# Message stage of a graph network: PE serves four of five blocks in groups 3 and 7, and VectorE makes the next step's hot matrices ahead of the addition to POOL's gathered rows

## What was changed

The number of PE's blocks becomes a list over the groups: four in groups 3 and 7, three in the others, so PE has 32 blocks and POOL 18. The L2 loop runs over 64 steps of 25 tiles; 54 of them carry a chunk of POOL's (`CHUNK_AT`), and in groups 3 and 7 the chunks sit on steps 0, 2 and 5 of eight. The sorting of 32 blocks in the weights passes follows a list of slots, `SORT_AT`, instead of three blocks to two groups. In a step of VectorE's L2 loop, `unit_hots` of the next step stands ahead of `arrive`.

```diff
-    PEG = 3
-    POG = GT - PEG
-    PE_BLOCKS = [g * GT + POG + i for g in range(GROUPS) for i in range(PEG)]
-    POOL_BLOCKS = [g * GT + i for g in range(GROUPS) for i in range(POG)]
+    PEG = [4 if g in (3, 7) else 3 for g in range(GROUPS)]
+    POG = [GT - n for n in PEG]
+    MOST = max(PEG)
+    PE_BLOCKS = [g * GT + POG[g] + i for g in range(GROUPS) for i in range(PEG[g])]
+    POOL_BLOCKS = [g * GT + i for g in range(GROUPS) for i in range(POG[g])]
     NPE, NPO = len(PE_BLOCKS), len(POOL_BLOCKS)
     CPB = TILES // CHUNK
-    CPG = POG * CPB
     NCH = NPO * CPB
     MSGS = 4
...
-    FROM = [(k * PEG * NPP + CPG // 2) // CPG for k in range(CPG + 1)]
-    SUBS = []
+    PER_STEP = HALF
+    CHUNK_AT, PLACE, SUBS = {}, {}, []
+    FIRST_STEP, CHUNKS_TO = [], []
     for g in range(GROUPS):
-        for k in range(CPG):
-            todo, now = (FROM[k], FROM[k + 1]), []
-            lo = todo[0]
-            while lo < todo[1]:
-                hi = min(todo[1], (lo // NPP + 1) * NPP, lo + 5)
-                now.append((g * PEG + lo // NPP, lo % NPP, (hi - 1) % NPP + 1))
-                lo = hi
+        FIRST_STEP.append(len(SUBS))
+        steps, ours = PEG[g] * NPP // PER_STEP, POG[g] * CPB
+        hosts = [m * steps // ours for m in range(ours)]
+        before_g = sum(POG[:g]) * CPB
+        for k in range(steps):
+            u = len(SUBS)
+            PLACE[u] = (k, g)
+            CHUNK_AT[u] = before_g + hosts.index(k) if k in hosts else None
+            now, lo = [], k * PER_STEP
+            while lo < (k + 1) * PER_STEP:
+                now.append((sum(PEG[:g]) + lo // NPP, lo % NPP, lo % NPP + 5))
+                lo += 5
             SUBS.append(now)
-    SUB_AT = [sum(len(now) for now in SUBS[:c]) for c in range(NCH + 1)]
+        CHUNKS_TO.append(before_g + ours)
+    NST = len(SUBS)
+    FIRST_STEP.append(NST)
+    for u in range(-2 * CPB, 0):
+        PLACE[u], CHUNK_AT[u] = (0, -1), u
+    for k in range(2 * CPB):
+        PLACE[NST + k], CHUNK_AT[NST + k] = (k, GROUPS), NCH + k
+    SORT_AT = [3 * b for b in range(20)] + [60, 63, 67, 70, 73, 77, 80, 83, 87, 90, 93, 97]
+    assert len(SORT_AT) == NPE and all(b - a >= 3 for a, b in zip(SORT_AT, SORT_AT[1:]))
+    SUB_AT = [sum(len(now) for now in SUBS[:u]) for u in range(NST + 1)]
...
 
-                for c in range(lo, hi):
+                for u in range(lo, hi):
+                    if 0 <= u + 2 < NST and CHUNK_AT[u] is None:
+                        load_unit(u + 2)
+                    if CHUNK_AT[u] is None:
+                        continue
+                    c = CHUNK_AT[u]
                     i = c // CPB + 2
...
             def load_unit(u):
 
...
-                for c in range(FIRST, NCH + NORM_STEP + 1):
-                    k, g = c % CPG, c // CPG
-                    units = len(SUBS[c]) if 0 <= c < NCH else 0
+                for u in range(FIRST, NST + NORM_STEP + 1):
+                    (k, g), c = PLACE[u], CHUNK_AT[u]
+                    units = len(SUBS[u]) if 0 <= u < NST else 0
                     if units:
-                        unit(c, 0)
-                    if 1 <= c <= NCH:
-                        collect_unit(c - 1, len(SUBS[c - 1]) - 1)
-                    if 0 <= c + 2 < NCH:
+                        unit(u, 0)
+                    if 1 <= u <= NST:
+                        collect_unit(u - 1, len(SUBS[u - 1]) - 1)
+                    if c is not None and 0 <= c + 2 < NCH:
                         spread(c + 2)
-                    if 0 <= c - 1 < NCH:
-                        collect(c - 1)
+                    last = CHUNK_AT[u - 1]
+                    if last is not None and 0 <= last < NCH:
+                        collect(last)
                     for n in range(1, units):
-                        unit(c, n)
-                        collect_unit(c, n - 1)
+                        unit(u, n)
+                        collect_unit(u, n - 1)
                     if g >= 1 and k == 0:
                         node_steps(L2, g - 1, "linear")[0]()
 
...
+                    sort_ranks(SORT_AT.index(slot - 2))
+                    sort_half(SORT_AT.index(slot - 2), 0)
+
             def weights_pass(k):
 
                 first = (L1A, L1B).index(k) * GROUPS
                 for g in range(GROUPS + 1):
-                    a = (first + g) // 2 * 3
-                    if g % 2 == 0 and a and (g < GROUPS or k == L1B):
-                        sort_half(a - 1, 1)
-                    if g % 2 == 0 and g < GROUPS:
-                        sort_runs(a)
...
 
-                for c in range(FIRST, NCH + NORM_STEP + 1):
-                    k, g = c % CPG, c // CPG
-                    i = (c + 2) // CPB
-                    if (c + 2) % CPB == 0 and 0 <= i < NPO:
-                        hot(i)
-                    if 0 <= c + 1 < NCH:
-                        local_keys(c + 1)
-                    if 0 <= c < NCH:
-                        unit_slot_hots(c)
-                    if 0 <= c + 1 < NCH:
-                        slots_of(c + 1)
-                    if 0 <= c < NCH:
-                        arrive(c)
-                    if c + 1 == 0:
+                for u in range(FIRST, NST + NORM_STEP + 1):
+                    (k, g), c = PLACE[u], CHUNK_AT[u]
+                    ahead = c + 1 if c is not None and 0 <= c + 1 < NCH else None
+                    if c is not None and (c + 2) % CPB == 0 and 0 <= c + 2 < NCH:
+                        hot((c + 2) // CPB)
+                    if ahead is not None:
+                        local_keys(ahead)
+                    if 0 <= u < NST:
+                        unit_slot_hots(u)
+                    if ahead is not None:
+                        slots_of(ahead)
+                    if u + 1 == 0:
                         dst_half(GROUPS - 1, "linear")
                         v.wait_ge(qparts_rdy, GT)
                         split_sources(0)
-                    if 0 <= c + 1 < NCH:
-                        unit_hots(c + 1)
-                    if c + 1 == 0:
+                    if 0 <= u + 1 < NST:
+                        unit_hots(u + 1)
+                    if u + 1 == 0:
                         split_sources(1)
                         v.wait_ge(tab_out, 16 * GROUPS)
                         v.wait_ge(qparts_rdy, GROUPS)
+                    if c is not None and 0 <= c < NCH:
+                        arrive(c)
```

More of the change, by code:

```diff
@@ L119, in build_program @@
     FIRST = -2
-    assert FROM[1] == HALF and TILES % CHUNK == 0 and RUN % 2 == 0 and 2 * HALF == NPP
+    assert TILES % CHUNK == 0 and RUN % 2 == 0 and 2 * HALF == NPP
     COUNTS, WEIGHTS = "counts", "weights"
@@ L310, in build_program @@
         assert P + HALF + P // 2 + 13 + P <= BLOCKS
-        EDGE_OF = [GT * g + POG + i for g in range(GROUPS) for i in range(PEG + 1)]
+        EDGE_OF = [GT * g + GT - MOST + i for g in range(GROUPS) for i in range(MOST + 1)]
         NB = len(EDGE_OF)
@@ L323, in build_program @@
         hist_f = total[0].rearrange("p j d -> p (j d)")[:, 0:2 * NB]
[L324 to L326 removed]
+        hist_n = in_room(b0row, 0, GROUPS * MOST)
+        hist_max = in_room(b0row, GROUPS * MOST, 1)
+        assert 2 * NB <= GT * D and GROUPS * MOST < D
         firsts = in_room(operand_room, 0, BLOCKS)
@@ L841, in run @@
                             first = (L1A, L1B).index(k) * GROUPS
-                            load_sort(first // 2 * 3 + 2)
-                            for g in range(1, GROUPS):
-                                load_a(k, g)
+                            for g in range(GROUPS):
+                                if g:
+                                    load_a(k, g)
                                 if k == L1A and g == 3:
                                     store_e()
-                                b = (first + g) // 2 * 3
-                                for b in (b + 3, b + 4) if g % 2 else (b + 2,):
-                                    if b < NPE:
+                                at = (first + g + 1) * GT
+                                for b in range(2, NPE):
+                                    if at <= SORT_AT[b] < at + GT or (at == GT and SORT_AT[b] < GT):
                                         load_sort(b)
-                                if k == L1B:
+                                if k == L1B and g:
                                     store_nodes(k, g - 1, mode)
@@ L993, in beside_weights @@
                 first = (L1A, L1B).index(k) * GROUPS
-                for g in range(GROUPS + 1):
-                    a = (first + g) // 2 * 3
[L996 to L999, removed]
+                for g in range(GROUPS):
+                    for b in range(GT):
+                        slot = (first + g) * GT + b
+                        if slot in SORT_AT:
+                            sort_values(SORT_AT.index(slot))
                     if g and k == L1B:
                         split_dst(g - 1)
-                    if g % 2 == 0 and g < GROUPS:
```

(38 more changed lines are left out.)

110 lines of the change are left out of this document (43 added, 67 removed).

## The program it belongs to

```python
def _L2_gnn_ref(h, e, src, dst, W1, b1, W2, b2):
    x = jnp.concatenate([h[src], h[dst], e], axis=1)
    m = jax.nn.relu(x @ W1 + b1) @ W2 + b2
    h_new = jax.ops.segment_sum(m, dst, num_segments=h.shape[0])
    return h_new
...
x = _layernorm(x + _L0_gnn_ref(x, src, dst, L0_gnn_W, L0_gnn_b), axis=-1)
x = _layernorm(x + _L1_gnn_ref(x, edge_weight, src, dst), axis=-1)
x = _layernorm(x + _L2_gnn_ref(x, edge_weight1, src, dst, L2_gnn_W1, L2_gnn_b1, L2_gnn_W2, L2_gnn_b2), axis=-1)
x = _layernorm(x + _L3_gnn_ref(x, edge_index, ...), axis=-1)
```

## The kernel as it stood

| what | before |
|---|---|
| time, median of 3 | 3670.21 us |
| profiled execution: its time | 3674.98 us |
| profiled execution: its span | 3673.2 us |
| PE busy | 3071.9 us (84%) |
| DVE busy | 2212.3 us (60%) |
| POOL busy | 1224.9 us (33%) |
| ACT busy | 1011.4 us (28%) |
| mean granted TensorE clock | 0.924 |
| HBM traffic over the span | 244 GB/s |

### Its profile

One profiled execution on the slowest core, in us unless ns is written; L12 is line 12 of the kernel. 1 busy time (PEld: TensorE's weight loads), 2 busy tenths in 40 slices (PEclk: granted clock), 3 DMA queues, 4 the chain that ended last, 5 costly groups with the idle time before them and its releaser, 6 DMA issues.

```text
span 3673.2 us, 127161 instructions
## 1 busy us (share of the span) xinstructions
PE 3071.9 (84%) x56384; PEld 2905.8 (79%) x56384; DVE 2212.3 (60%) x2894; ACT 1011.4 (28%) x2184; POOL 1224.9 (33%) x1252
## 2 busy tenths in 40 slices
PE   0777999999998788888888848887687777899998
PEld 0667999999998688888888847776676666799898
DVE  8985677677676776666777665565455555511122
ACT  0016777787776000000000012222121222200000
POOL 4588200000001111111111137777777676411100
PEclk9997999999998799999999969888798888999999
DMA  4315787788778699998888835444444444499797
GB/s 126 105 46 179 271 288 273 262 289 288 268 273 286 254 375 378 385 381 356 358 359 361 356 113 137 145 143 140 133 134 135 134 141 134 144 365 342 294 384 315
DMA packets 285690, 904.35 MB, mean 246 GB/s; under 512 B 97944, under 2 KB 162702, under 8 KB 256850
## 3 DMA queue, kind: packets, MB, share of 16 engines
q1 hardware_dynamic: 235802, 857.37, 60.7%
q0 software_dynamic: 35520, 36.44, 6.0%
q10 hardware_dynamic: 13832, 2.70, 0.4%
HBM read 644.17 MB, written 252.83 MB: 244 GB/s over the span
## 4 chain that ended last, share of the span: by engine, by line
issue 32%; PE 22%; DMA 15%; POOL 11%; DVE 11%; SPq 3%; POOLq 2%; DVEq 2%; ACT 0%; ACTq 0%
DMA stream<-sorted_edges 9%; PE ps L1459 8%; POOL stream L936 7%; PE ps L1454 6%; DMA stream<-a_weights 5%; PE ps L1562 2%; POOL wend L909 2%; SPq L784 2%; PE ps L1642 2%; POOL stream L916 2%; DVE operand_room L2300 1%; DVE junk L1780 1%; PE ps L1673 1%; DVE operand_room L2318 1%; DVEq L2326 1%
## 5 line engine op out<-in xcount | busy, mean ns | idle before, releaser
L936 POOL DMA_INDIRECT stream<-table,stream x660 | 766.9, 1162 | 264.7 <-issue 199.7
L1411 PE MATMUL ps<-operand_room 64*128 64x50 bf16 (+1 forms) x18750 | 636.2, 221 | 42.9 <-POOLq L578 15.6
L1411 PEld LDWEIGHTS ps<-operand_room 64*128 64x128 bf16 x18750 | 613.9, 163 | 69.2 <-POOLq L578 15.8
L1459 PE MATMUL ps<-stream,node_room 125*64 125x125 f32 x10000 | 581.0, 277 | 59.3 <-DMA stream<-a_weights 50.4
L1459 PEld LDWEIGHTS ps<-stream,node_room 125*64 125x64 f32 x10000 | 559.2, 141 | 69.7 <-DMA stream<-a_weights 56.2
L1115 ACT CAST stream<-ps 128x500 bf16<-128x500 f32 (+2 forms) x700 | 431.6, 634 | 222.7 <-PE ps L1411 179.2
L1115 ACT COPY stream<-ps 128x500 f32<-128x500 f32 (+2 forms) x700 | 422.9, 620 | 0.0
L1673 PE MATMUL ps<-operand_room,stream 125*128 125x64 bf16 x3000 | 209.8, 198 | 152.2 <-DVEq L2374 137.7
L1454 PE MATMUL ps<-operand_room,stream 125*125 125x192 bf16 x3750 | 320.5, 247 | 4.4 <-POOLq L578 4.4
L1454 PEld LDWEIGHTS ps<-operand_room,stream 125*125 125x125 bf16 x3750 | 314.9, 137 | 4.7 <-POOLq L578 4.7
L1673 PEld LDWEIGHTS ps<-operand_room,stream 125*128 125x128 bf16 x3000 | 162.6, 101 | 187.4 <-DVEq L2374 142.4
(11 more groups left out here) (293 smaller groups left out, 4553.0 us busy)
## 6 DMA issues: line engine op xcount, KB each, us to landing
stream<-a_weights SPq DMA_DIRECT2D x100, 3125.0 KB, 15.1
a_weights<-stream SPq DMA_DIRECT2D x500, 312.5 KB
stream<-a_counts SPq DMA_DIRECT2D x100, 1562.5 KB, 9.1
a_counts<-stream SPq DMA_DIRECT2D x500, 156.2 KB
stream<-sorted_edges SPq DMA_DIRECT2D x80, 781.2 KB
node_room<-sorted_edges SPq DMA_DIRECT2D x40, 781.2 KB
stream<-dst_run SPq DMA_DIRECT2D x20, 1031.2 KB
stream<-table,stream POOLq DMA_INDIRECT x660
```

The lines of the kernel that those rows point to most:

```text
L936: pool.indirect_dma_start(emsg[s][:, t, :], None, tables[L2][:, :], bass.IndirectOffsetOnAxis(src_t[j % 3][:, at:at + 1], 0))\
L1411: ins = pe.matmul(out if step == 0 else out[:, 1:2], low[s][rows_a, :, t], planes[s][rows_a, t // TI, what, :, t % TI], start=step == 0, s ...
L1459: ins = pe.matmul(ps_sum[SUM_BANK[MATRIX[k]][b]][half:half + D, 0:Q], tab_in_of(k)[0:Q, h, :], a[0:Q, h, :], start=h < 2, stop=h >= NPP - 2)
```

## Forecast, written ahead of the run

The prediction took POOL as close to a bound in the message stage, with sorted_edges transfers a second bound just above. Its sum: 3670 - 40 (message stage) + 10 (weights passes) = 3640 us, range 3598 to 3682 us.

## Measured

The kernel now needs 2.9% more time.

The changed kernel takes 3774.97 us (median of ten runs, 3759.75 to 3806.34), the kernel before 3668.18 us in the same comparison: a ratio of 1.0291, with a 95% interval of 1.0254 to 1.0328. It is 107 us slower, and the forecast was 30 us faster. The profiled execution has a span of 3787.3 us, 114 us more than that of before.

The account below looks back on a forecast made before the run.

Parts of the forecast that it names:

- Two more sorts cost 10 us: Weights passes: two more sorted blocks cost PE 7 us each, 14 us together, partly hidden under matrix loads; 10 us added.
- POOL is relieved of 97 us: Message stage: two more blocks on PE take 66 gathers of 1.46 us each from POOL, 97 us, not all reaching the end.
- The groups with eight steps take 103 us, the others 98: Message stage: at 145 GB/s, groups 3 and 7 stay at 103 us; the other eight fall from 103 to about 98.
- a path to a slower time, the loads as a limit at their mean rate: Message stage: sorted_edges loads limit, stage 20 us longer, 3700 us with the sorts; chance of over 0.5% slower 0.14.
- The hot matrices ahead of the addition take lateness off TensorE: Message stage: this order takes the gathers' lateness, not the loads', off PE's wait of 137.7 us; no separate gain given.

## Afterwards

### Why the prediction was wrong

Forecast: 3640 us, with the message stage 40 us shorter and the weights passes 10 us longer. Measured: 3775 us, 107 us slower than before and beyond the range. The main cause is the new spacing of the sorts in the weights passes, 65 us in their first 60 block slots; the second is four more steps of loads in the message stage, 36 us. These stretches are from the two traces, whose spans differ by 114 us; another 11 us stand ahead of the first sort. Of the forecast's terms the message stage was off by 76 us and the passes by 56.

**Two more sorts cost 10 us: this step failed.** The prediction took the work of two more sorts on TensorE, 14 us, and forgave some. The sorts had moved too: to make room for 32 in 100 slots, the first twenty stand at every third slot instead of slots 0, 3 and 7 of ten. With the old 30 sorts, but 29 of them at every third slot, the kernel took 3753.2 us, against 3686.6 us with the old slots and all else equal: 67 us for no added work (83 us by the two traces, in slots 0 to 97). The spacing sets at which place in a group of five a sort falls. In the old list a sort began at places 0, 2 and 3 alone; in the new it also begins at places 1 and 4, and at place 4 its ranks on VectorE stand behind the taking of the last group's sums, which TensorE hands over one slot later. At slot 40 VectorE idled 11.07 us, the last 6.8 with the sort's input ready, and TensorE then waited 7.11 us for the sort. TensorE's idle time in the 60 slots grew by 37 us, and its granted clock fell from 0.96 to 0.90. With those sorting steps put ahead of the sums in the first 60 slots, the kernel took 3727.4 us and the slots 558 instead of 594 us. The other 29 us are not fully told; some 15 of them lie in slots 50 to 60, at the start of the second pass.

**POOL is relieved of 97 us: right.** Its busy and issue time fell by 99 us. But it spent them in waiting: for TensorE to give its buffers back it waited 172.9 instead of 37.7 us.

**The groups with eight steps take 103 us, the others 98: this step failed.** It took 145 GB/s for the limit of the memory transfers and divided the stage's bytes by it. Groups 3 and 7 took 128 and 115 us, and the others what they took before. A load of a step's sorted edges is two broadcasts to 125 partitions. Their queue held 29.8% of the time of sixteen DMA engines from 2400 to 2600 us, the time of 4.8 engines, and as much in the kernel before. Cut into 112, 13 and 128 partitions, the same rows (and three unused ones) let the message stage fall from 1062 to 899 us, VectorE's wait for them from 294 to 3.9 us, and the whole kernel to 3611.7 us. With three fifths of the bytes, but 31 partitions in one broadcast, the stage took 1113 us. The Trainium skill, DMA: Bandwidth & Descriptors, section "Why a DMA increments its semaphore by 16 and not by 1", states that a transfer goes to the largest number of engines, at most 16, that divides the slowest dimension of both its sides: that is 5 for 125, 1 for 31, 16 for 112 and 128. The traces agree with it: the share of 29.8% against 5/16, the 57.9% of the wide cut, which is more than the time of five engines, and the order in which the three cuts came out. By the same rule one engine has 31 rows to move where each of five has 25, which fits a load that comes later with fewer bytes. That is argued: no trace here shows single engines.

The profile of the kernel before held the hint: 130 to 149 GB/s in most slices of the message stage, beside 356 to 385 in the weights passes ahead of it, at a DMA share of 0.44. It was not the memory's limit, as slices of the same stage reached 329 GB/s with the wide cut. The prediction also named a path to a slower time, the loads as a limit at their mean rate, and priced it at 20 us. The effect is this one, and it took 36 us; it was held for less likely than it was. Its sum doesn't come out either: four steps of 17 us are 68 us, of which it kept 20, and by its bytes, 2 MB more at 134 GB/s, it would be some 16 us. An estimate from the profile before would have hit it: the SP queue moved 22.78 MB from 2400 to 2600 us, 114 GB/s, and its bytes in the stage, broadcasts and steps together, grow from 60 x 1.6 + 20 x 1.03 = 117 MB to 64 x 1.6 + 18 x 1.03 = 121 MB. At that rate they take 1024 and 1061 us; the stage took 1026 and 1062.

**The hot matrices ahead of the addition take lateness off TensorE: small.** With the addition put back ahead, the kernel took 3766.1 us, its message stage 1069 instead of 1062 us; with this order as the only change, the kernel took 1.0015 (0.9978 to 1.0052) of the time before. TensorE's wait for the hot matrices fell from 137.7 to 116.9 us in the changed kernel, while VectorE's for the loads grew from 184 to 294 us, and that wait stands in its program in either order.

The idea of the split was sound where the loads don't pace: with the wide cut in both, the message stage takes 988 us with three blocks of five everywhere and 899 us with the change, as POOL's busy and issue time fell from 982 to 890 us.

Left open: some 6 us ahead of the first sort (its scan starts at 1246 to 1253 us in the kernels with 32 sorts, at 1242 to 1245 us in those with 30); the other 14 of the 29 us in the weights passes; what of the 89 us is the order's; and which part of the wide cut did it, the 112 and 13 partitions, the 128, or one more transfer in a load, as the three were changed together.

### What to carry to other kernels

Price a moved schedule by where its pieces fall in each engine's program, not by the work that it adds: an engine that works in order passes on a wait for a thing it needn't have first, and here 67 us came with no added work. When the rate of transfers is flat and well under what the same queue reaches elsewhere, count the partitions of the transfers before taking the rate for a limit: two broadcasts to 125 partitions cost more here than one to 112 and 13 and one to 128 with three unused. Lightening one engine pays only up to the next pace, so take away the second bound as a test before forecasting what the first is worth.

### What was not expected of the hardware

A broadcast of 31 partitions beside one of 125 came no sooner than two of 125, at three fifths of the bytes; the same rows on 112, 13 and 128 partitions took the rate from 2560 to 2660 us from a mean of 131 to 194 GB/s, with slices of up to 329. POOL's gathers hardly suffered from it: 1195 instead of 1162 ns each with the wide loads. And TensorE pays for a wait twice: behind the idle 7.11 us, 33 matmuls took 3.78 us at a granted clock of 0.50 (1.2 GHz), where 33 at 1.00 (2.4 GHz) took 2.25. The mean granted clock from 1700 to 1800 us was 0.86 after and 0.95 before.
